# Summing attention's denominators on TensorE over both key tiles, without pair additions on GpSimd

## The chip, the cores and the metric

The kernel runs on one core of one Trainium2 chip. The metric is the device time of one execution in microseconds, as the median of the runs shown; less is better. One further execution was taken by the hardware profiler, and all rows below come from it.

## The reference

Four images of 128 channels and 16 x 16 pixels go through a convolutional attention layer and then, as 4 x 256 tokens of 128 numbers, through an attention layer of 8 heads of 16 numbers and a layer of 8 experts, of which two are chosen per token. The change concerns the middle one. Cut to what matters:

```python
def _L1_attn_ref(x, Wk, Wq, Wv):
    k = (x @ Wk).reshape(B, N, H, -1)
    q = (x @ Wq).reshape(B, N, H, -1)
    v = (x @ Wv).reshape(B, N, H, -1)
    scores = jnp.einsum('bnhd,bmhd->bnmh', k, q) / jnp.sqrt(jnp.asarray(dk, x.dtype))
    attn = jax.nn.softmax(scores, axis=-2)
    out = jnp.einsum('bnmh,bmhd->bnhd', attn, v)
    return out.reshape(B, N, -1)
...
t = _to_tokens(x)
t = t + _L1_attn_ref(_ln_t(t), L1_attn_Wk, L1_attn_Wq, L1_attn_Wv)
t = t + _L1_ffn_ref(_ln_t(t), L1_ffn_gate_w, L1_ffn_w1, L1_ffn_b1, L1_ffn_w2, L1_ffn_b2)
```

The softmax runs over the 256 keys m. The kernel sums the products with the values and the denominators separately and divides last.

## The kernel before, in words

Each engine has its own program in one order written by hand, and semaphores tie the programs together. Channels lie on the 128 partitions, tokens along the row. The 1,024 tokens are worked on in two halves of 512 tokens, which are two images each.

The attention runs in **units** u = 0 to 7: image b = u // 2, and g = u % 2 for the even or the odd heads, so a unit has four heads j. Units 0 to 3 are the first half (p = 0), units 4 to 7 the second (p = 1). The 256 keys of an image are two tiles, mt = 0 and 1, of 128 partitions. A unit goes through these steps:

- `scores(u, s)` on TensorE (L899, L900): for each head j a strip of 32 rows of the array, four float32r matmuls of 256 columns each, alternating between the two lines. In the first half a slot s holds two heads, in the second one.
- `exps(u, s)` on ScalarE (L431): the exponentials of a slot go to the tile `probs`, and `prob_ready` counts the slots.
- `pair(u, s)` on GpSimd (L329): the exponentials of the two key tiles are added to each other into the tile `pairs`; `paired` counts the slots.
- `attend(u, 0)` on TensorE (L913): the products with the values `vpad`, for each key tile and head one float32 matmul of 128 rows on 32 columns of the array, strip j. The order goes round the four strips, and then on to the next key tile.
- `attend(u, 1)` on TensorE (L919): the denominators, one matmul per head of a block of ones with `pairs`, into the other half of the same PSUM bank; `pv_done` counts the units.
- `attend(b)` on VectorE (L633 to L638), once per two units: reciprocal, product, and addition to the layer's input.

Each float32 matmul stands in the trace as two passes, so L913 has 16 records per unit and L919 has 8.

In the first half TensorE's program is one sequence, into which the layer norm of the second half of the tokens is woven (`norm_mean(1)` L816, `norm_var(1)` L823, `norm_spread(1)` L832). Between its variance and its spread VectorE computes the inverse root in `norm_rstd` (L573 to L580): eleven small instructions, one after the other.

```python
            for u in range(4):
                if u == 0:
                    norm_mean(1)
                if u == 1:
                    norm_var(1)
                if u == 2:
                    norm_spread(1)
                if u < 3:
                    for s in range(SLOTS[0]):
                        scores(u + 1, s)
                attend(u, 0)
                attend(u, 1)
            project(1, 0)
```

In the second half the units 4 to 7 stand between the steps n of the experts: `scores` of a unit at n = 14, 17, 20 and 23, `attend` three steps later and, for unit 7, at n = 24. Around them `up(n)` (L949 to L953) and `down(n - 3)` (L963 to L965) run on TensorE, the activation `gelu` (L455) and the high halves of the weights (L407) on ScalarE, the splits of the activations (L691, L693) and the weighing (L708) on VectorE, and the low halves of the weights (L317) and the additions of the experts' outputs (L337) on GpSimd. ScalarE loads a function table when it changes between exponentials and gelu.

Of the kernel before, what the change touches and what calls it, by code (L numbers as in the profile page):

```python
# [20 lines left out]
TOK = H * W  # L21
# [21 lines left out]
def hybrid_program(nc, x_in, x_kh_in_dram, convw, convb, bv, gamma, attw, gate, w12, b1, b2, consts, out):  # L43
# [6 lines left out]
    with ExitStack() as ctx:  # L50
        def sb(name, shape, dt=f32):
            return ctx.enter_context(nc.sbuf_tensor(name, shape, dt))

        def sem(name):
            return ctx.enter_context(nc.semaphore(name))
# [52 lines left out]
        vpad = sb("vpad", [128, T // 128, HEADS, 32])  # L108

        nmx = sb("nmx", [128, 2, T // 128, 128])  # L110
        probs = sb("probs", [128, 2, 4, 2, TOK])
        pairs = sb("pairs", [128, 2, 4, TOK])
        att = sb("att", [128, 2, TOK])


# [16 lines left out]
        PS = ctx.enter_context(nc.psum_tensor("PS", [128, 8, 512], f32))  # L132
# [21 lines left out]
        v_done, v_ready, vzero = sem("v_done"), sem("v_ready"), sem("vzero")  # L154
        raw_done, max_ready, q1_ready = sem("raw_done"), sem("max_ready"), sem("q1_ready")
        nmT_done, nmT_ready = sem("nmT_done"), sem("nmT_ready")
        score_done, prob_ready, paired, pv_done = sem("score_done"), sem("prob_ready"), sem("paired"), sem("pv_done")
        rcp_ready, att_ready, t2_ready = sem("rcp_ready"), sem("att_ready"), sem("t2_ready")

        logits_done, x2h_ready, x2l_ready = sem("logits_done"), sem("x2h_ready"), sem("x2l_ready")  # L160
# [11 lines left out]
        def cols(p):  # L172
            return slice(p * HALF, (p + 1) * HALF)
# [5 lines left out]
        SCORE_SLOTS = [[(0, 1), (2, 3)], [(4,), (5,), (6,)]]  # L179
        PV_BANK = [6, 7, 7, 7]  # L180

        SLOTS = [4 // len(RAW_SLOTS[p][0]) for p in range(NHALF)]

        def slots_before(p, n):

            return 4 * sum(SLOTS[:p]) + n * SLOTS[p]
# [39 lines left out]
        def scores_unit(n):  # L226

            u, rest = divmod(n - SCORES, UNIT_STEPS)
            return 4 + u if rest == 0 and 0 <= u < 4 else None

        def attend_unit(n):

            return LAST_UNIT if n == ATTEND_LAST else scores_unit(n - UNIT_STEPS) if n < ATTEND_LAST else None
# [69 lines left out]
        @block.gpsimd  # L303
        def _(pool):
            nc.gpsimd.memset(vpad[:, :, :, :], 0.0).then_inc(vzero, 1)
            nc.gpsimd.memset(nmx[:, :, :, :], 0.0).then_inc(vzero, 1)

            for q in range(KQ):
                pool.wait_ge(crcp_ready, q + 1)
                a = A[:, q * K4:(q + 1) * K4, :, :].rearrange("p k j v -> p (k j) v")  # L310
                nc.gpsimd.tensor_tensor(a, a, crcp[:, q, :].unsqueeze(2).broadcast_to([128, K4 * J, W]), ALU.mult)\
                    .then_inc(A_ready, 1)

            def low_weights(k, s, n):

                pool.wait_ge((whi1_ready, whi2_ready)[n], k + 1)
                nc.gpsimd.tensor_tensor(wst[s][2 * n + 1][:, :], raw[s][:, n * HID:(n + 1) * HID],  # L317
                                        wst[s][2 * n][:, :].bitcast(f32), ALU.subtract)\
                    .then_inc((wlo1_ready, wlo2_ready)[n], 1)

            def pair(u, s):

                p = u // 4
                w = len(SCORE_SLOTS[p][0])
                pool.wait_ge(prob_ready, slots_before(p, u % 4) + s + 1)
                if u >= 2:
                    pool.wait_ge(pv_done, u - 1)
                a = probs[:, u % 2, w * s:w * s + w, :, :]
                nc.gpsimd.tensor_tensor(pairs[:, u % 2, w * s:w * s + w, :], a[:, :, 0, :], a[:, :, 1, :], ALU.add)\  # L329
                    .then_inc(paired, 1)  # L330

            def accumulate(k, s, p):

                pool.wait_ge(part_ready, k + 1)
                if not (isinstance(k, int) and k == 0):
                    pool.wait_ge(acc_done, k)
                nc.gpsimd.tensor_tensor(t2[:, cols(p)], t2[:, cols(p)], part[:, s, :], ALU.add).then_inc(acc_done, 1)  # L337

            for k in range(2):
                low_weights(k, k, 0)  # L340
                low_weights(k, k, 1)
            for u in range(4):
                for s in range(SLOTS[0]):
                    pair(u, s)

            for n in range(MT * FREE - MT):
                if scores_unit(n):
                    for s in range(SLOTS[1]):
                        pair(scores_unit(n), s)
                k = n // MT  # L350
                if k and n % MT == 0:
                    low_weights(k + 1, (k + 1) % 2, 0)
                if k and n % MT == MT - 1:
                    low_weights(k + 1, (k + 1) % 2, 1)
                if n >= WEIGH_LAG and n % MT == 0:
                    k = (n - WEIGH_LAG) // MT
                    accumulate(k, k % 2, k // E)

            with pool.Fori(FREE // 2, VISITS // 2) as i:
                for s in range(2):  # L360
                    low_weights(2 * i + s, s, 0)
                    low_weights(2 * i + s, s, 1)
                    accumulate(2 * i + s - 3, 1 - s, 1)
            for k in range(VISITS - 3, VISITS):
                accumulate(k, k % 2, 1)
# [410 lines left out]
        def _(pe):  # L776
            mm = nc.tensor.matmul
# [7 lines left out]
            for b in range(B):  # L785
                for kt in range(2):
                    i = 2 * b + kt
                    toks = x_kh[:, i * 128:(i + 1) * 128]
                    last = mm(PS[:, 4 + i // 4, (i % 4) * C:(i % 4 + 1) * C], toks, convw_sb[:, QK:QK + C],
                              start=True, stop=True)  # L790
# [59 lines left out]
            def head_rows(j):  # L850
                return slice(32 * j, 32 * j + 32)
# [48 lines left out]
                        last = mm(o, q1[g][rows, m], kl[g][rows, tok], start=False, stop=True)  # L900
                last.then_inc(score_done, 1)

            def attend(u, sums):

                b, g, p = u // 2, u % 2, u // 4
                if not sums:
                    pe.wait_ge(prob_ready, slots_before(p, u % 4 + 1))
                    if g == 0 and b >= 1 and PV_BANK[b] == PV_BANK[b - 1]:
                        pe.wait_ge(t2_ready, b)

                    for mt in range(2):
                        for j in range(4):
                            mm(PS[head_rows(j), PV_BANK[b], 0:TOK], vpad[:, 2 * b + mt, 2 * j + g, :],  # L913
                               probs[:, u % 2, j, mt, :], start=(g == 0 and mt == 0), stop=(g == 1 and mt == 1),
                               skip_group_check=True)
                else:
                    pe.wait_ge(paired, slots_before(p, u % 4 + 1))
                    for j in range(4):
                        last = mm(PS[head_rows(j), PV_BANK[b], TOK:2 * TOK], ones_par[:, g, :],  # L919
                                  pairs[:, u % 2, j, :], start=False, stop=(g == 1), skip_group_check=True)  # L920
                    last.then_inc(pv_done, 1)

            def logits(p):
                pe.wait_ge(xn_ready, NHALF + p + 1)
# [66 lines left out]
# [7 lines that stand above are left out]
                if u < 3:  # L998
                    for s in range(SLOTS[0]):
                        scores(u + 1, s)  # L1000
                attend(u, 0)
                attend(u, 1)
            project(1, 0)
            project(1, 1)
            norm_mean(2)
# [6 lines left out]
            for n in range(MT * FREE):  # L1012
                for t, s in raw_slots(n):
                    raw_scores(t, s)
                if n == RAW0 + RAW_STEPS:
                    max_transpose(1)
                if scores_unit(n):
                    for s in range(3):
                        scores(scores_unit(n), s)
                up(n, n // MT, n % (2 * MT))  # L1020
                if scores_unit(n):
                    scores(scores_unit(n), 3)
                for p in range(NHALF):
                    g = n - GATING[p]
                    if g == G_LOGITS:
                        logits(p)
                    if g == G_ROWS:
                        comb_rows(p)
                if n == NORM:
                    norm_mean(3)  # L1030
                if n >= LAG:
                    down(n - LAG, (n - LAG) // MT, (n - LAG) % (2 * MT))
                if attend_unit(n):
                    attend(attend_unit(n), 0)
                    attend(attend_unit(n), 1)
                if n == NORM + 1:
                    norm_var(3)
                if n == NORM + 2:
                    norm_spread(3)
# [55 lines left out]
```

## Time and profile before

| | |
|---|---|
| median of 3 runs | 250.94 us (250.66 to 252.25) |
| the profiled execution | 250.82 us |
| its span, first to last instruction | 249.0 us |
| mean granted TensorE clock | 0.894 |
| busy: TensorE, VectorE | 73%, 72% of the span |
| busy: ScalarE, GpSimd | 47%, 40% |

The profiled execution has 1.82 us around its span. A busy share is a mean over stages that are limited by different things. In the rows, a start is counted in microseconds from the first instruction. PE is TensorE, DVE VectorE, ACT ScalarE and POOL GpSimd. The granted clock is a share of 2.4 GHz; 0.50 is the lower level, 1.2 GHz.

### The profile page before, as it was taken

Reading aid. Unit: us, or ns where it says so; the run is one execution under the profiler, and the core shown is the slowest. Engines: PE = TensorE matmul, PEld = TensorE weight load, DVE = VectorE, ACT = ScalarE, POOL = GpSimd, SP = SyncE. Lnnn points to the kernel's source line nnn. Section 1 sums busy time; section 2 is a strip of 40 time slices with the busy share of each in tenths; the row PEclk is TensorE's granted clock in tenths of the full one; section 3 lists DMA queues with packets and bytes.
Section 4 is the critical chain, followed back from the end, with each engine's and each line's share of the span. In section 5 each row is a group of like instructions: output and inputs, shape, how many; then the busy total and the mean of one; then the engine's idle time right before and its main releaser. Section 6 shows DMA issues by size and latency. Waiting matters only on the chain.

```text
span 249.0 us, 3392 instructions
## 1 busy us (share of the span) xinstructions
PE 181.3 (73%) x1188; PEld 119.3 (48%) x1188; DVE 178.9 (72%) x302; ACT 117.3 (47%) x176; POOL 99.3 (40%) x82
## 2 busy tenths in 40 slices
PE   3930495846957769999798899696849669678682
PEld 0620353424534356666465565375637447356350
DVE  0593034388375687898747774969999999999992
ACT  0534010500543348977798869242457356336420
POOL 6038300000484000124679656524427463747424
PEclk9975566875699979999999889979999999999998
DMA  5715910000000000048202200202202590221001
GB/s 173 275 45 168 255 41 0 0 1 3 0 0 3 1 0 0 3 171 252 85 0 88 84 1 3 84 0 86 87 0 86 161 322 28 85 84 42 0 0 42
DMA packets 9855, 17.17 MB, mean 69 GB/s; under 512 B 2016, under 2 KB 4448, under 8 KB 9840
## 3 DMA queue, kind: packets, MB, share of 16 engines
q1 hardware_dynamic: 8768, 16.62, 20.7%
q10 hardware_dynamic: 1072, 0.35, 0.6%
q8 instruction: 9, 0.15, 0.2%
q14 instruction: 6, 0.05, 0.1%
HBM read 15.37 MB, written 1.61 MB: 68 GB/s over the span
## 4 chain that ended last, share of the span: by engine, by line
PE 33%; DVE 30%; issue 15%; ACT 9%; DMA 5%; POOL 4%; SPq 1%; POOLq 1%; DVEq 0%; ACTq 0%
DVE hh L691 8%; DVE nmx L620 4%; DVE hl L693 4%; PE PS L949 4%; PE PS L963 3%; POOL pairs L329 3%; DMA combB<-x_kh 3%; PE PS L950 3%; PE PS L953 3%; PE PS L965 2%; PE PS L964 2%; DVE part L708 2%; PE PS L816 2%; PE PS L840 2%; DMA combB<-attn_scratch 2%
## 5 line engine op out<-in xcount | busy, mean ns | idle before, releaser
L693 DVE TENSOR_TENSOR hl<-G,hh 128x512 fp32r<-128x512 f32 x64 | 62.7, 979 | 5.5 <-ACT G L455 3.6
L455 ACT ACTIVATE G<-PS,b_sb 128x512 f32<-128x512 f32 x48 | 32.9, 687 | 26.7 <-PE PS L953 26.6
L691 DVE CAST hh<-G 128x512 fp32r<-128x512 f32 x50 | 33.2, 663 | 13.8 <-ACT G L455 13.8
L329 POOL TENSOR_TENSOR pairs<-probs 128x256 f32<-128x256 f32 (+1 forms) x24 | 22.0, 951 | 47.8 <-ACT probs L431 47.8
L317 POOL TENSOR_TENSOR wst_w2l<-raw,wst_w2h 128x512 fp32r<-128x512 f32 x16 | 23.3, 1458 | 41.4 <-ACT wst_w2h L407 41.4
L963 PE MATMUL PS<-hh,wst_w2h 128*128 128x512 f32 x64 | 28.8, 449 | 13.9 <-DVE hl L693 11.3
L317 POOL TENSOR_TENSOR wst_w1l<-raw,wst_w1h 128x512 fp32r<-128x512 f32 x16 | 23.6, 1473 | 29.2 <-ACT wst_w1h L407 29.1
L337 POOL TENSOR_TENSOR t<-t,part 128x512 f32<-128x512 f32 x16 | 23.3, 1457 | 14.9 <-DVE part L708 14.7
L949 PE MATMUL PS<-x2h,wst_w1h 128*128 128x512 f32 x64 | 28.2, 440 | 0.6 <-ACT G L455 0.5
L964 PE MATMUL PS<-hh,wst_w2l 128*128 128x512 f32 x64 | 25.8, 403 | 0.0
L965 PE MATMUL PS<-hl,wst_w2h 128*128 128x512 f32 x64 | 25.8, 403 | 0.0
L950 PE MATMUL PS<-x2h,wst_w1l 128*128 128x512 f32 x64 | 25.6, 400 | 0.0
L953 PE MATMUL PS<-x2l,wst_w1h 128*128 128x512 f32 x64 | 25.4, 397 | 0.0
L431 ACT ACTIVATE probs<-PS 128x512 f32<-128x512 f32 (+1 forms) x24 | 16.1, 739 | 19.6 <-PE PS L900 19.6
L963 PEld LDWEIGHTS PS<-hh,wst_w2h 128*128 128x128 f32 x64 | 12.1, 190 | 24.8 <-DVE hl L693 16.7
L620 DVE TENSOR_REDUCE nmx<-PS 128x2 f32<-128x512 f32 (+1 forms) x24 | 19.7, 859 | 0.7 <-PE PS L870 0.7
L455 ACT ACTIVATE G<-PS,b1c 128x512 f32<-128x512 f32 x16 | 11.0, 689 | 16.5 <-PE PS L953 12.3
L806 PE MATMUL PS<-combB 128*128 128x256 f32 x16 | 7.0, 595 | 12.6 <-DMA combB<-attn_scratch 12.6
L949 PEld LDWEIGHTS PS<-x2h,wst_w1h 128*128 128x128 f32 x64 | 12.2, 191 | 6.8 <-issue 2.6
L870 PE MATMUL PS<-qs,kh 32*128 32x256 f32 x64 | 11.3, 390 | 5.7 <-DVE nmx L620 3.3
L965 PEld LDWEIGHTS PS<-hl,wst_w2h 128*128 128x128 f32 x64 | 12.4, 193 | 2.9
L953 PEld LDWEIGHTS PS<-x2l,wst_w1h 128*128 128x128 f32 x64 | 12.3, 192 | 2.9
(93 smaller groups left out, 294.1 us busy)
## 6 DMA issues: line engine op xcount, KB each, us to landing
raw<-w SPq DMA_DIRECT2D x16, 512.0 KB, 3.3
combB<-comb_rows SPq DMA_DIRECT2D x16, 256.0 KB, 5.2
attn_scratch<-combB SPq DMA_DIRECT2D x4, 256.0 KB, 2.0
combB<-attn_scratch SPq DMA_DIRECT2D x4, 256.0 KB, 4.8
x_sb<-x SPq DMA_DIRECT2D x2, 256.0 KB, 3.1
combB<-x_kh SPq DMA_DIRECT2D x1, 512.0 KB, 6.7
out<-t SPq DMA_DIRECT2D x2, 256.0 KB, 2.0
attw_sb<-attw SPq DMA_DIRECT2D x1, 320.0 KB, 7.3
```

The costliest lines, as they stand in the source:

```text
L317: nc.gpsimd.tensor_tensor(wst[s][2 * n + 1][:, :], raw[s][:, n * HID:(n + 1) * HID], wst[s][2 * n][:, :].bitcast(f32), ALU.subtract)\
L329: nc.gpsimd.tensor_tensor(pairs[:, u % 2, w * s:w * s + w, :], a[:, :, 0, :], a[:, :, 1, :], ALU.add)\
L455: nc.scalar.activation(G[:, s % GR, :], PS[:, U_BANK[s % 2], :], ACT.Gelu, bias=bias)\
L620: nc.vector.tensor_reduce(cols16, PS[:, banks[0]:banks[0] + w, :].rearrange("p b (g m) -> p b g m", g=2), AX.X, ALU.max, negate=True).then ...
L691: nc.vector.tensor_copy(hh[s % HR][:, :], G[:, s % GR, :]).then_inc(hh_ready, 1)
L693: nc.vector.tensor_tensor(hl[s % HR][:, :], G[:, s % GR, :], hh[s % HR][:, :].bitcast(f32), ALU.subtract)\
L949: mm(o, w[0][:, ms], x2h[:, cols(p)], start=True, stop=False)
L950: mm(o, w[1][:, ms], x2h[:, cols(p)], start=False, stop=False)
L953: mm(o, w[0][:, ms], x2l[:, cols(p)], start=False, stop=True).then_inc(up_done, 1)
L963: mm(o, w[2][:, ms], hh[s % HR][:, :], start=(m == 0), stop=False)
L964: mm(o, w[3][:, ms], hh[s % HR][:, :], start=False, stop=False)
L965: mm(o, w[2][:, ms], hl[s % HR][:, :], start=False, stop=(m == MT - 1)).then_inc(down_done, 1)
```

## The change

The additions on GpSimd and the tile `pairs` go. TensorE sums the denominators over both key tiles of `probs` itself: eight matmuls per unit in place of four. Products and sums are written together, and the order is now by head: for one strip j both key tiles, products and sums in turn, then the next strip. The wait for a unit's exponentials becomes one wait for each slot.

```diff
-        pairs = sb("pairs", [128, 2, 4, TOK])
...
-            def pair(u, s):
-
-                p = u // 4
-                w = len(SCORE_SLOTS[p][0])
-                pool.wait_ge(prob_ready, slots_before(p, u % 4) + s + 1)
-                if u >= 2:
-                    pool.wait_ge(pv_done, u - 1)
-                a = probs[:, u % 2, w * s:w * s + w, :, :]
-                nc.gpsimd.tensor_tensor(pairs[:, u % 2, w * s:w * s + w, :], a[:, :, 0, :], a[:, :, 1, :], ALU.add)\
-                    .then_inc(paired, 1)
...
-            for u in range(4):
-                for s in range(SLOTS[0]):
-                    pair(u, s)
-
             for n in range(MT * FREE - MT):
-                if scores_unit(n):
-                    for s in range(SLOTS[1]):
-                        pair(scores_unit(n), s)
...
-            def attend(u, sums):
+            def attend(u):
 
                 b, g, p = u // 2, u % 2, u // 4
-                if not sums:
-                    pe.wait_ge(prob_ready, slots_before(p, u % 4 + 1))
-                    if g == 0 and b >= 1 and PV_BANK[b] == PV_BANK[b - 1]:
-                        pe.wait_ge(t2_ready, b)
-
+                if g == 0 and b >= 1 and PV_BANK[b] == PV_BANK[b - 1]:
+                    pe.wait_ge(t2_ready, b)
+                w = len(SCORE_SLOTS[p][0])
+                for j in range(4):
+                    if j % w == 0:
+                        pe.wait_ge(prob_ready, slots_before(p, u % 4) + j // w + 1)
                     for mt in range(2):
-                        for j in range(4):
-                            mm(PS[head_rows(j), PV_BANK[b], 0:TOK], vpad[:, 2 * b + mt, 2 * j + g, :],
-                               probs[:, u % 2, j, mt, :], start=(g == 0 and mt == 0), stop=(g == 1 and mt == 1),
-                               skip_group_check=True)
-                else:
-                    pe.wait_ge(paired, slots_before(p, u % 4 + 1))
-                    for j in range(4):
+                        mm(PS[head_rows(j), PV_BANK[b], 0:TOK], vpad[:, 2 * b + mt, 2 * j + g, :],
+                           probs[:, u % 2, j, mt, :], start=(g == 0 and mt == 0), stop=(g == 1 and mt == 1),
+                           skip_group_check=True)
                         last = mm(PS[head_rows(j), PV_BANK[b], TOK:2 * TOK], ones_par[:, g, :],
-                                  pairs[:, u % 2, j, :], start=False, stop=(g == 1), skip_group_check=True)
-                    last.then_inc(pv_done, 1)
+                                  probs[:, u % 2, j, mt, :], start=False, stop=(g == 1 and mt == 1),
+                                  skip_group_check=True)
+                last.then_inc(pv_done, 1)
```

In the changed kernel L913 becomes L894, L919 becomes L897, and the scores are L880 and L881. The last matmul of unit 1's scores and unit 0 on TensorE, before (`x7` stands for seven more of the same; `cst` holds the block of ones, and the numbers are rows x columns):

```order
L900 MATMUL PS<-kl,q 128x256
L913 MATMUL PS<-probs,vpad 32x256 [waits prob_ready]
L913 MATMUL PS<-probs,vpad 32x256 x7
L919 MATMUL PS<-pairs,cst 32x256 [waits paired]
L919 MATMUL PS<-pairs,cst 32x256 x3
L823 MATMUL PS<-cst,sq 128x1 [waits sq_ready]
```

The same place in the changed kernel, up to the third strip (the rest of unit 0 goes on in the same way, and L804, the variance, follows):

```order
L881 MATMUL PS<-kl,q 128x256
L894 MATMUL PS<-probs,vpad 32x256 [waits prob_ready]
L897 MATMUL PS<-probs,cst 32x256
L894 MATMUL PS<-probs,vpad 32x256
L897 MATMUL PS<-probs,cst 32x256
L894 MATMUL PS<-probs,vpad 32x256
L897 MATMUL PS<-probs,cst 32x256
L894 MATMUL PS<-probs,vpad 32x256
L897 MATMUL PS<-probs,cst 32x256
L894 MATMUL PS<-probs,vpad 32x256 [waits prob_ready]
```

Four matmuls of one strip now stand together, and a second wait stands between the second strip and the third. On GpSimd, from the low halves of the second expert's weights on, before:

```order
L317 TENSOR_TENSOR wst_w1l<-raw,wst_w1h 128x512 [waits whi1_ready]
L317 TENSOR_TENSOR wst_w2l<-raw,wst_w2h 128x512 [waits whi2_ready]
L329 TENSOR_TENSOR pairs<-probs 128x512 [waits prob_ready] x4
L329 TENSOR_TENSOR pairs<-probs 128x512 [waits pv_done,prob_ready] x4
L317 TENSOR_TENSOR wst_w1l<-raw,wst_w1h 128x512 [waits whi1_ready]
```

And in the changed kernel:

```order
L316 TENSOR_TENSOR wst_w1l<-raw,wst_w1h 128x512 [waits whi1_ready]
L316 TENSOR_TENSOR wst_w2l<-raw,wst_w2h 128x512 [waits whi2_ready]
L316 TENSOR_TENSOR wst_w1l<-raw,wst_w1h 128x512 [waits whi1_ready]
L316 TENSOR_TENSOR wst_w2l<-raw,wst_w2h 128x512 [waits whi2_ready]
```

GpSimd has nothing left to do in the first half's attention.

## Rows read from the trace of the kernel before

**Rows 1.** The page: busy time of each engine; the chain's shares by engine

```profile
PE 181.3 (73%) x1188; PEld 119.3 (48%) x1188; DVE 178.9 (72%) x302; ACT 117.3 (47%) x176; POOL 99.3 (40%) x82
...
PE 33%; DVE 30%; issue 15%; ACT 9%; DMA 5%; POOL 4%; SPq 1%; POOLq 1%; DVEq 0%; ACTq 0%
```

**Rows 2.** The chain that ended last, 76 to 84 us: start, length, what

```profile
77.36 2.68 POOL pairs L329 x2
...
80.08 0.68 PE PS L919 x8
```

**Rows 3.** Timeline of GpSimd, 66 to 74 us: start, length, engine, line, instruction

```profile
68.48 2.50 POOL L329 TENSOR_TENSOR pairs<-probs 128x512 f32<-128x512 f32 x2 [0.75 <-ACT probs L431]
71.33 2.48 POOL L329 TENSOR_TENSOR pairs<-probs 128x512 f32<-128x512 f32 x2 [0.35 <-ACT probs L431]
```

**Rows 4.** Timeline of VectorE, 69 to 74 us

```profile
69.54 0.16 DVE L573 TENSOR_SCALAR nv<-PS 128x4 f32<-128x4 f32 x1 [2.71 <-PE PS L823]
69.74 1.28 DVE L574 TENSOR_SCALAR ny<-nv 128x4 int32<-128x4 int32 x1
...
71.45 1.17 DVE L580 SCALAR_TENSOR_TENSOR ny<-na,ny 128x4 f32<-128x4 f32 x1
72.65 1.18 DVE L578 TENSOR_TENSOR na<-ny 128x4 f32<-128x4 f32 x1
```

**Rows 5.** Timeline of VectorE, 86 to 90 us: the first and last of the eleven

```profile
87.17 0.16 DVE L573 TENSOR_SCALAR nv<-PS 128x4 f32<-128x4 f32 x1 [1.81 <-PE PS L823]
...
89.15 0.16 DVE L580 SCALAR_TENSOR_TENSOR ny<-na,ny 128x4 f32<-128x4 f32 x1
```

**Rows 6.** Timeline of TensorE's matmuls, 67 to 81 us

```profile
67.02 1.07 PE L913 MATMUL PS<-probs,vpad 128*32 128x256 f32 x16
67.91 0.61 PE L919 MATMUL PS<-pairs,cst 128*32 128x256 f32 x8
68.45 1.05 PE L823 MATMUL PS<-cst,sq 128*128 128x1 f32 x8
...
70.14 1.07 PE L913 MATMUL PS<-probs,vpad 128*32 128x256 f32 x16
...
74.87 0.65 PE L832 MATMUL PS<-cst,ny 128*128 128x128 f32 x4 [3.19 <-DVE ny L580]
75.45 0.42 PE L899 MATMUL PS<-kh,qs 32*128 32x256 f32 x4
75.67 0.31 PE L900 MATMUL PS<-kl,q 32*128 32x256 f32 x4
...
75.91 0.31 PE L900 MATMUL PS<-kl,q 32*128 32x256 f32 x4
76.15 1.07 PE L913 MATMUL PS<-probs,vpad 128*32 128x256 f32 x16
...
78.24 1.07 PE L913 MATMUL PS<-probs,vpad 128*32 128x256 f32 x16 [0.59 <-ACT probs L431]
...
80.65 1.98 PE L840 MATMUL PS<-xn,attw_sb 128*128 128x512 f32 x4
```

**Rows 7.** Timeline of ScalarE, 76 to 79 us: unit 3's exponentials

```profile
76.25 1.94 ACT L431 ACTIVATE probs<-PS 128x1024 f32<-128x1024 f32 x2 [4.08 <-PE PS L900]
```

**Rows 8.** The chain that ended last, 133 to 145 us

```profile
133.86 1.00 PE PS L913 x16
134.86 0.43 PE PS L919 x8
...
143.07 1.87 PE PS L913 x16
```

**Rows 9.** Timeline of TensorE and VectorE, 155 to 160 us

```profile
155.98 0.61 PE L919 MATMUL PS<-pairs,cst 128*32 128x256 f32 x8
...
158.14 1.75 DVE L633 RECIPROCAL att<-PS 128x256 f32<-128x256 f32 x1
```

**Rows 10.** One window: length; busy time per engine; granted clock, DMA share, GB/s

```profile
141.60:145.00 3.40, 3.40 (x23) 1.65 (x27) 0.72 (x2) 3.10 (x5) 2.19 (x4) 0.50 0.33 133
```

More of the change, by code:

```diff
@@ L156, in hybrid_program @@
         nmT_done, nmT_ready = sem("nmT_done"), sem("nmT_ready")
-        score_done, prob_ready, paired, pv_done = sem("score_done"), sem("prob_ready"), sem("paired"), sem("pv_done")
+        score_done, prob_ready, pv_done = sem("score_done"), sem("prob_ready"), sem("pv_done")
         rcp_ready, att_ready, t2_ready = sem("rcp_ready"), sem("att_ready"), sem("t2_ready")
@@ L1000, in _ @@
                         scores(u + 1, s)
-                attend(u, 0)
-                attend(u, 1)
+                attend(u)
             project(1, 0)
@@ L1033, in _ @@
                 if attend_unit(n):
-                    attend(attend_unit(n), 0)
-                    attend(attend_unit(n), 1)
+                    attend(attend_unit(n))
                 if n == NORM + 1:
```

## The prediction

> **What bounds the kernel now.** I read the busy times first. No engine fills the span: TensorE and VectorE are both busy for just over 70% of it, GpSimd for 40% [rows 1]. The chain of work that ended last passes from engine to engine, and GpSimd has only 4% of it [rows 1]. So a share of busy time cannot tell what GpSimd's pair additions are worth; one has to go to the two places where they run.
>
> The first place is the attention of the first half, from 67 to 81 us. There the chain runs through the additions themselves: the last two, 2.68 us, release the sums of unit 3, and these release the reciprocal [rows 2]. Unit 3's products with the values had started at 78.24, but its sums only at 80.08, and the next projection at 80.65 [rows 2, 6].
>
> A second effect of the additions lies further up in the same stretch and shows in no row of GpSimd's own. VectorE works there on the inverse root of the second half's variance: eleven instructions on 128x4 numbers. Between the first at 69.54 and the transposes at 74.87 that wait for the result lie 5.33 us [rows 4, 6]. The same eleven instructions take 2.14 us at 87.17, from 0.16 us each, while no addition runs [rows 5]. Three of them are long in the first stretch: 1.28, 1.17 and 1.18 us [rows 4]. GpSimd runs additions from 68.48 to 70.98 and from 71.33 to 73.81 [rows 3], and each long instruction ends as an addition does: 69.74 + 1.28 = 71.02, 71.45 + 1.17 = 72.62 (halfway through the second pair of additions), 72.65 + 1.18 = 73.83. So the additions hold up VectorE, VectorE holds up the transposes, and these stand on TensorE ahead of unit 3's scores [rows 6]. That is the larger part of what the change can give.
>
> The second place is the second half's attention, between the first matmuls of the experts, from 122 to 157 us. GpSimd is in no wait of TensorE that matters there: after the products of unit 4 the sums follow at once on the chain [rows 8]. In units 4 and 5 products and sums are themselves on the chain; units 6 and 7 are not, because VectorE starts the last reciprocal at 158.14, 1.55 us after the sums end at 156.59 [rows 9].
>
> **The change part by part.** *What is removed.* All 24 additions, and the waits for them. In the second half I count this at nothing: the low halves of the weights, which stand behind the additions on GpSimd, wait for ScalarE's high halves. In the first half it gives the two things above.
>
> *What is added.* Each unit has 8 products with values as before, and 8 sums where there were 4. A float32 matmul runs as two passes. At the full clock, four passes, one in each 32-column strip of the array, go side by side: the 16 passes of the products start at 67.02 and the sums at 67.91, so four sets of four take 0.89 us, 0.22 each [rows 6]. Before, a unit needs 6 sets, 1.32 us. After, it needs 8, 1.76 us, 0.44 more, if the strips still run side by side.
>
> *What is moved.* This condition is the crux. Before, the order goes round the four strips; after, it gives all eight passes of one strip and then those of the next. If TensorE started matmuls strictly in the order of the program, the strips would follow each other. The rows on the scores speak against that. The scores' 16 matmuls are written strip by strip too, four in a row for each strip of 32 rows, and alternate between two lines; yet four of the first line start at 75.45, four of the second at 75.67, and the whole 16 are through before the products start at 76.15, 0.70 us later [rows 6]. The Trainium skill says otherwise (TensorE: Matmul & The Clock Gate, section The mechanism): matmuls keep the program's order in start and end, and only weight loads are pulled ahead. By that rule the time of the rival called strictly in order, below, would come out; the trace does not agree with it for strips of rows, since the 16 matmuls do not start in their order. The products themselves are evidence for strips of columns, but shallow: each has its two passes one behind the other in the program, and still a set holds one pass of each strip.
>
> How far ahead TensorE can look is what no row shows. In the scores the fourth strip starts with 12 matmuls ahead of it in the program. After, it has 24 passes ahead. I take full overlap, as the nearest row shows it, and keep the other end as a rival. The same page gives TensorE's queue 64 entries (its table of specifications); a unit's 32 passes with a weight load each would just fill it, and by that figure the sum below stands; no row shows the length.
>
> *The first half, step by step.* Unit 0 starts at 67.02 and is 0.44 longer, so the variance starts at 68.45 + 0.44 = 68.89. VectorE's first instruction follows 1.09 later as now [rows 4, 6], at 69.98, and with 2.14 and 0.06 for the hand-over the transposes could start at 72.18. TensorE gets there later: unit 1 at 68.89 + 1.69 = 70.58, and 1.43 + 0.44 after that, at 72.45. That is 2.42 earlier than 74.87. Unit 3's scores follow 0.58 later at 73.03, unit 2's products 0.70 after that at 73.73, and ScalarE's exponentials 0.80 after the scores' start, from 73.83 to 75.77 (they take 1.94) [rows 6, 7]. Unit 2 keeps TensorE until 73.73 + 1.76 = 75.49. Unit 3's first two strips go then, the other two 0.05 behind the exponentials, at 75.82; with 1.87 the next projection starts at 77.69. It is 80.65 now: **-2.96 us**. What stands behind it (reciprocal, mean, variance, projections) keeps its order and its lengths, so it moves as a whole.
>
> *The second half.* Units 4 and 5 are on the chain [rows 8]. Unit 4 costs +0.44. Unit 5 falls in the one stretch where the granted clock is at the lower level, 0.50 from 141.6 to 145.0 [rows 10]; its products take 1.87 on the chain against unit 4's 1.00, so two more sets cost 0.88 there. Units 6 and 7 together cost 0.88 against the slack of 1.55: nothing. The second half's attention now waits for the exponentials slot by slot, four waits in place of one; behind such a wait stand the rest of the unit and the next matmuls of the experts. The exponentials belong to a unit that was finished three steps earlier, so I count nothing; the bound is 0.05 a wait, as at 78.24.
>
> *The sum.* Unit 5 as now: -2.96 + 0.44 + 0.88 = -1.64. Whether the low stretch comes again, no row tells. TensorE is busy in all of its 3.40 us [rows 10], so at the full level these take half: 1.7 us at most are to be had. In that case -2.96 + 0.44 + 0.44 - 1.7 = -3.78. The profiled execution took 250.82 us, its span 249.0 and 1.82 around it; that is 0.12 under the median of the three runs, 250.94. So the ends are 249.2 and 247.0. I take **248.3**, a little nearer to the first, which is what the row shows.
>
> **Rivals.** *The queue is too short (slower).* Let a unit take a us from its first pass until the next unit could start. Then the projection of the first half starts at 67.02 + 4a + 1.69 + 1.28 + three gaps of 0.11 (1.43 less the 1.32 of the passes) = 70.32 + 4a, against 80.65, and units 4 and 5 add 2(a - 1.32): in all 6a - 12.97; units 6 and 7 add what 2(a - 1.32) exceeds the slack of 1.55. The gain is gone from a = 2.15 on. If two strips run at a time, a = 16 x 0.22 = 3.52: the first half loses 3.75, units 4 and 5 4.4, units 6 and 7 4.4 less 1.55, so +11.0: **261.8**. Between, at a = 2.5, it is 250.82 + 2.03 + 0.81 = 253.7. For it: nothing in the trace has 24 passes ahead. Against: 12 are no obstacle.
>
> *Strictly in order.* a = 32 x 0.22 = 7.04: +17.8, +11.4 and +9.9, about **290**. The scores' rows and the products' two passes speak against it.
>
> *The additions were not what held VectorE up.* Then the transposes come at 69.98 + 5.33 - 0.44 + 0.44 = 75.31, the exponentials end at 78.63, the projection is at 80.55, 0.10 earlier than now, and units 4 and 5 add 0.88 to 1.32: about **251.8**. Against it stand the three ends that coincide and the 2.14 us of the later stretch.
>
> **Chances.** The measurement tells a change from none from about 1%, here 2.5 us. Full overlap: 0.73, of which half is over 1% faster (the low stretch goes) and half within it. Too short a queue: 0.16, of which 0.13 slower by over 1% and 0.03 within. Strictly in order: 0.06. VectorE not held up by the additions: 0.05, within 1%. So faster 0.36, within 1% 0.44, slower 0.20. The range reaches from 246.5, half a microsecond under the lower end, to 253.7, where the short queue has a = 2.5; beyond lie about 0.16.
>
> **What will show it.** In the changed kernel the 32 passes of a unit should start in eight sets 0.22 apart, both lines mixed and the strips level with each other; if they come strip after strip, the prediction is wrong and the time is far above the range. The eleven small instructions of VectorE should all be near 0.16 us, the transposes should wait for TensorE's own order and not for VectorE, and the projection should start near 77.7 us. In the second half, look at whether the granted clock falls near unit 5: that decides between 249.2 and 247.0. If the first half is 3 us shorter and the end is not, something behind 81 us kept its own time, and the step "moves as a whole" fails.

## The result and the profile after

The changed kernel is slower: 267.75 us in the median of 10 runs (264.72 to 268.96) against 250.14 us of the kernel before (247.87 to 252.25, 10 runs). The ratio is 1.070, with a 95% interval from 1.065 to 1.075. Medians here and below take every run, ratios only those within 1.5% of the fastest run of the same kernel. The profiled execution took 266.0 us, its span 264.2 us, at a mean granted clock of 0.901 (before 0.894).

The page after, its busy times and the chain's shares by engine, answers to [rows 1]:

```profile
PE 205.4 (78%) x1252; PEld 134.7 (51%) x1252; DVE 171.9 (65%) x302; ACT 117.1 (44%) x176; POOL 79.1 (30%) x58
...
PE 44%; DVE 27%; issue 13%; ACT 7%; DMA 5%; POOL 1%; SPq 1%; DVEq 1%; POOLq 0%; ACTq 0%
```

GpSimd has lost its 24 additions, and with them nearly all of its place on the chain (4% before). TensorE has 64 more records, the passes of 32 more sums, and 24 us more of busy time; its share of the chain goes from 33% to 44%.

Where that comes from is seen in TensorE's timeline after, 65 to 87 us, which answers to [rows 6] (L894 products, L897 sums, L804 variance, L813 transposes, L821 projection):

```profile
65.89 0.62 PE L894 MATMUL PS<-probs,vpad 128*32 128x256 f32 x2
66.35 0.59 PE L897 MATMUL PS<-probs,cst 128*32 128x256 f32 x2
66.78 0.62 PE L894 MATMUL PS<-probs,vpad 128*32 128x256 f32 x4
67.21 0.62 PE L897 MATMUL PS<-probs,cst 128*32 128x256 f32 x4
67.67 0.62 PE L894 MATMUL PS<-probs,vpad 128*32 128x256 f32 x4
...
69.46 0.59 PE L894 MATMUL PS<-probs,vpad 128*32 128x256 f32 x2
69.89 0.59 PE L897 MATMUL PS<-probs,cst 128*32 128x256 f32 x2
70.42 1.05 PE L804 MATMUL PS<-cst,sq 128*128 128x1 f32 x8
...
76.63 0.65 PE L813 MATMUL PS<-cst,ny 128*128 128x128 f32 x4
77.21 0.42 PE L880 MATMUL PS<-kh,qs 32*128 32x256 f32 x4
...
86.01 1.98 PE L821 MATMUL PS<-xn,attw_sb 128*128 128x512 f32 x4
```

Read the counts. Before, a set of four passes started every 0.22 us and the 16 products of a unit stood in one group. Now the first two groups hold two passes each: one strip alone for 0.89 us, which is four of its eight passes. From 66.78 the groups hold four, which is two strips side by side: the second half of one and the first half of the next. Two passes of a strip lie between 66.35 and 66.78, so a step is 0.216 us. At the end, from 69.46, one strip is alone again. So strip j + 1 starts when strip j is at its fifth pass, and a unit takes 4 + 3 x 4 + 4 = 20 steps, 4.3 us, in place of eight. From unit 0's start to the variance it is 4.53 us; less the hand-over of 0.11, a unit takes a = 4.42 us.

VectorE after, 71 to 78 us (the first two and the last of the eleven small instructions, then the first that reads the transposes), answers to [rows 4]:

```profile
71.51 0.16 DVE L554 TENSOR_SCALAR nv<-PS 128x4 f32<-128x4 f32 x1 [5.67 <-PE PS L804]
71.70 0.17 DVE L555 TENSOR_SCALAR ny<-nv 128x4 int32<-128x4 int32 x1
...
73.49 0.16 DVE L561 SCALAR_TENSOR_TENSOR ny<-na,ny 128x4 f32<-128x4 f32 x1
77.31 0.69 DVE L568 TENSOR_TENSOR xn<-dev,PS 128x512 f32<-128x512 f32 x1 [3.66 <-PE PS L813]
```

The eleven take 2.14 us, as foreseen. GpSimd has no instruction between 60 and 90 us. But the transposes come at 76.63, three microseconds after the result is there, with no wait in their row: they stand behind unit 1 in TensorE's own order.

The chain of work that ended last, 82 to 88 us after, answers to [rows 2]: no GpSimd, but groups of four passes from end to end, and two where the last strip is alone.

```profile
84.32 0.46 PE PS L894 x4
84.78 0.43 PE PS L897 x4
85.21 0.43 PE PS L894 x2
85.64 0.45 PE PS L897 x2
86.11 1.77 DVE att L614
```

In the second half the last reciprocal now waits for TensorE, which answers to [rows 9]; VectorE after, 168 to 176 us:

```profile
174.37 1.76 DVE L614 RECIPROCAL att<-PS 128x256 f32<-128x256 f32 x1 [3.35 <-PE PS L897]
```

One window after around unit 5, which answers to [rows 10] (length; busy PE, PEld, DVE, ACT, POOL; granted clock; DMA share; GB/s): the mean of 0.76 holds a stretch of the lower clock level there again.

```profile
150.00:157.00 7.00, 7.00 (x37) 3.25 (x36) 1.12 (x2) 3.15 (x5) 2.97 (x2) 0.76 0.22 77
```

The two traces side by side give the loss by place, us (the last reciprocal is that of units 6 and 7):

| from, to | before | after | difference |
|---|---|---|---|
| start, unit 0 | 67.02 | 65.89 | -1.13 |
| unit 0, projection | 13.63 | 20.12 | +6.49 |
| projection, unit 4 | 53.14 | 53.14 | 0.00 |
| unit 4, last reciprocal | 24.35 | 35.22 | +10.87 |
| last reciprocal, end of span | 90.86 | 89.83 | -1.03 |

The sum is 15.2, the difference of the profiled executions (266.0 - 250.82). The first row is no part of the change: in the six profiles with the scores of before unit 0 starts anywhere from 65.89 to 67.72. Of the last row, 0.96 us comes before the next transposes, L832 (after L813): 12.12 us at a granted 0.86 before, 11.16 us at 0.96 after. That the change itself makes this difference is not shown.

### The profile page after: what moved, and what is told of

Same layout as the page of the kernel before. It is cut to its first block, busy times and chain, and to the rows that moved or that the text cites. A ratio compares the mean times of both kernels' runs of the same rounds, so it can differ in the third digit from the quotient of the medians.

```text
span 264.2 us, 3476 instructions
## 1 busy us (share of the span) xinstructions
PE 205.4 (78%) x1252; PEld 134.7 (51%) x1252; DVE 171.9 (65%) x302; ACT 117.1 (44%) x176; POOL 79.1 (30%) x58
## 4 chain that ended last, share of the span: by engine, by line
PE 44%; DVE 27%; issue 13%; ACT 7%; DMA 5%; POOL 1%; SPq 1%; DVEq 1%; POOLq 0%; ACTq 0%
DVE hh L672 8%; PE PS L894 7%; PE PS L897 7%; DVE nmx L601 4%; PE PS L928 3%; DMA combB<-x_kh 3%; DVE hl L674 3%; PE PS L932 2%; PE PS L929 2%; ACT G L436 2%; DVE part L689 2%; PE PS L942 2%; DMA combB<-attn_scratch 2%; PE PS L821 2%; PE PS L944 2%
## 5 line engine op out<-in xcount | busy, mean ns | idle before, releaser
L674 DVE TENSOR_TENSOR hl<-G,hh 128x512 fp32r<-128x512 f32 x64 | 59.1, 924 | 5.5 <-ACT G L436 3.6
L316 POOL TENSOR_TENSOR wst_w1l<-raw,wst_w1h 128x512 fp32r<-128x512 f32 x16 | 24.2, 1511 | 91.1 <-ACT wst_w1h L388 91.1
L672 DVE CAST hh<-G 128x512 fp32r<-128x512 f32 x50 | 32.3, 646 | 21.2 <-ACT G L436 21.1
L316 POOL TENSOR_TENSOR wst_w2l<-raw,wst_w2h 128x512 fp32r<-128x512 f32 x16 | 24.7, 1544 | 63.9 <-ACT wst_w2h L388 63.8
L894 PE MATMUL PS<-probs,vpad 128*32 128x256 f32 x128 | 25.0, 397 | 0.0
L897 PE MATMUL PS<-probs,cst 128*32 128x256 f32 x128 | 24.5, 385 | 0.0
L614 DVE RECIPROCAL att<-PS 128x256 f32<-128x256 f32 x4 | 7.0, 1756 | 12.1 <-PE PS L897 12.1
```

The source lines that it names most:

```text
L672: nc.vector.tensor_copy(hh[s % HR][:, :], G[:, s % GR, :]).then_inc(hh_ready, 1)
L674: nc.vector.tensor_tensor(hl[s % HR][:, :], G[:, s % GR, :], hh[s % HR][:, :].bitcast(f32), ALU.subtract)\
```

## The experiments

Three theories were set against each other.

- **A, four for a strip.** Each strip of the array holds four passes with their weights, one that runs and three that wait. A fifth for the same strip stops the whole line of the program, also for strips that are free, until the first of the four is through.
- **B, one short queue.** Three passes wait in all, whichever strip they are for.
- **C, going back.** A pass that returns to PSUM columns which its strip wrote earlier (products, sums, products again) stops the line, and the number of passes is not what counts.

### e1_four: the same passes, four of a strip together

```diff
-                for j in range(4):
-                    if j % w == 0:
-                        pe.wait_ge(prob_ready, slots_before(p, u % 4) + j // w + 1)
-                    for mt in range(2):
+                for mt in range(2):
+                    for j in range(4):
+                        if mt == 0 and j % w == 0:
+                            pe.wait_ge(prob_ready, slots_before(p, u % 4) + j // w + 1)
```

> The changed kernel with the order by key tile first: for each key tile, strip by strip, products and then sums, so that four passes of one strip stand together where the changed kernel has eight. Theory A (a strip holds four passes, one running and three waiting; a fifth stops the whole line): all four strips start level, eight sets of 0.22 us, 1.7 us per unit; the rest of the prediction's sum then holds, 1.6 to 3.8 us faster than before (ratio 0.985 to 0.994). Theory B (only three passes may wait in all, whatever their strip): the strips start 0, 0, 2 and 3 sets late, eleven sets, 2.4 us per unit, and the time is 1 to 3 us above before. Theory C (a pass that goes back to the PSUM columns of an earlier pass of its strip stops the line): eight sets as in A.

Measured: 244.8 us in the median of 6 runs, before 249.99 us in 17 runs; ratio 0.986, interval 0.980 to 0.993. It is faster than both kernels, than the one before by under 2%. TensorE's timeline of this kernel, 66 to 77 us:

```profile
66.19 0.66 PE L894 MATMUL PS<-probs,vpad 128*32 128x256 f32 x8
66.64 0.64 PE L897 MATMUL PS<-probs,cst 128*32 128x256 f32 x8
67.08 0.65 PE L894 MATMUL PS<-probs,vpad 128*32 128x256 f32 x8
67.51 0.65 PE L897 MATMUL PS<-probs,cst 128*32 128x256 f32 x8
68.09 1.05 PE L804 MATMUL PS<-cst,sq 128*128 128x1 f32 x8
...
71.68 0.65 PE L813 MATMUL PS<-cst,ny 128*128 128x128 f32 x4
```

Groups of eight, two passes of each of four strips, every 0.44 us: the four strips are level and a unit has its eight sets. From unit 0 to the variance it is 1.90 us, 1.79 without the hand-over. TensorE has as many records as in the changed kernel, 1,252, and as many waits, so the order of the two loops alone decides between 1.79 and 4.42 us a unit. Against B: when the fourth strip starts its first pass, three strips have three passes each behind their running one, nine in all.

### e2_round: all products round the strips, then all sums

```diff
+                for mt in range(2):
+                    for j in range(4):
                         ...  # wait and products, as in e1_four
+                for mt in range(2):
+                    for j in range(4):
                         last = mm(...)  # sums
```

> The changed kernel with the order of before: round the four strips for the products of each key tile, then round the strips for the sums of each key tile; two passes of a strip stand together. Theories A, B and C all expect eight level sets, 1.7 us per unit, and a time 1.6 to 3.8 us under before. If it is as slow as the changed kernel, the order is not the cause, but the added passes are.

Measured: 246.1 us in the median of 6 runs, ratio 0.990 (0.984 to 0.995). Two passes of a strip together are as good as four: unit 0 starts at 67.72 and the variance at 69.59, 1.87 us, and the projection follows unit 0 by 10.64 us (e1_four 10.74). The intervals do not part the two versions.

### e3_six: six passes of a strip together

```diff
                 for j in range(4):
                     for mt in range(2):
                         ...  # products
+                        if mt == 0:
+                            mm(...)  # sums
+                mt = 1
+                for j in range(4):
+                    last = mm(...)  # sums
```

> The changed kernel with six passes of a strip together (products and sums of the first key tile, products of the second), strip by strip, and then the sums of the second key tile round the strips. Theory A: each strip starts two sets after the one before it, 0, 0.43, 0.86 and 1.3 us, fourteen sets, 3.0 us per unit, about 7 us above before. Theory C: the fifth pass of a strip goes back to the columns of the first, so each strip starts four sets after the one before it, 0, 0.86, 1.7 and 2.6 us, as in the changed kernel.

Measured: 256.3 us in one run. TensorE's timeline of this kernel, unit 0 (L894 products, L898 and L903 sums):

```profile
66.30 0.62 PE L894 MATMUL PS<-probs,vpad 128*32 128x256 f32 x2
66.76 0.38 PE L898 MATMUL PS<-probs,cst 128*32 128x256 f32 x1
66.76 0.40 PE L894 MATMUL PS<-probs,vpad 128*32 128x256 f32 x1
66.97 0.38 PE L898 MATMUL PS<-probs,cst 128*32 128x256 f32 x1
67.00 0.56 PE L894 MATMUL PS<-probs,vpad 128*32 128x256 f32 x2
67.22 0.38 PE L898 MATMUL PS<-probs,cst 128*32 128x256 f32 x1
67.22 0.56 PE L894 MATMUL PS<-probs,vpad 128*32 128x256 f32 x2
```

The first strip has its two products at 66.30 and its sums at 66.76. At 66.76 a product of the next strip starts beside them; the third strip follows at 67.22 and the fourth at 67.69, 0.46 apart. With six together the next strip starts when the one before is at its third pass, with eight at its fifth: from five on, n passes together cost n - 4 steps a strip, as A has it. By C the line would have stood at the fifth pass, which goes back to the columns of the first, until the fourth was through, and the strips would have been four steps apart.

### e4_unread: GpSimd's additions put back beside e1_four's order

TensorE sums over both key tiles as in e1_four. GpSimd makes the pair additions as before, and nobody reads their results; only the next exponentials into the same buffer wait for them.

```diff
+            for u in range(4):
+                for s in range(SLOTS[0]):
+                    pair(u, s)
...
+                    act.wait_ge(paired, slots_before((u - 2) // 4, (u - 2) % 4 + 1))
```

> The first of these kernels with GpSimd's pair additions put back, though nobody reads them (the exponentials of unit u wait until those of unit u - 2 have been read). If the additions held VectorE up, the eleven small instructions of the inverse root take some 5 us again instead of 2.2, the transposes wait for them, and the time is 2 to 3 us above the first of these kernels, at 0 to 1 us above before. If VectorE's delay had another cause, the two kernels take the same time.

Measured: 248.93 us in the median of 12 runs, widely spread (246.2 to 254.98); ratio 0.990 to the kernel before (0.986 to 0.995), e1_four 0.986 (0.980 to 0.993). The profiled spans are 244.4 and 242.8 us. The ratios do not part the two kernels, and the expected 0 to 1 us above before did not come; the place tells them apart. Timeline of this kernel, 69 to 75 us:

```profile
70.73 2.49 POOL L329 TENSOR_TENSOR pairs<-probs 128x512 f32<-128x512 f32 x2 [1.43 <-ACT probs L432]
70.75 1.27 DVE L580 SCALAR_TENSOR_TENSOR na<-na,nv 128x4 f32<-128x4 f32 x1
72.06 1.18 DVE L581 SCALAR_TENSOR_TENSOR ny<-na,ny 128x4 f32<-128x4 f32 x1
73.30 0.65 PE L833 MATMUL PS<-cst,ny 128*128 128x128 f32 x4 [1.79 <-DVE ny L581]
```

Two of the eleven instructions are long again, 1.27 and 1.18 us against 0.16, and each ends as an addition does: the second at 73.24, the two additions at 73.22. The transposes wait 1.79 us for VectorE, and start 7.35 us after unit 0 (65.95); in e1_four it is 5.49. So the additions do hold VectorE up, though no one on the path needs their results. The Trainium skill (SBUF — State Buffer, section Who interferes with whom) has the two engines share a port pair: a VectorE instruction with two inputs in SBUF contends with a GpSimd instruction that reads SBUF. The trace agrees: both long ones here have two such inputs. Before, L574 with its single input was long as well, 1.28 us [rows 4], so two inputs are not needed for the delay.

### b1_eight_rows and b2_four_rows: does it hold for strips of rows

Both are the kernel before with the scores of the first half computed twice, the second time over the same numbers. In b1_eight_rows the eight float32r matmuls of a strip stand together; in b2_four_rows the order goes round the strips with four, and then again.

```diff
 b1_eight_rows, for each head, behind its four matmuls
+                    for mt in range(2 if p == 0 else 0):
+                        ...
+                        mm(o, qs[g][rows, m], kh[g][rows, tok], start=True, stop=False)
+                        last = mm(o, q1[g][rows, m], kl[g][rows, tok], start=False, stop=True)
 b2_four_rows, scores_twice(u)
+                for rep in range(2):
+                    for j in range(4):
+                        ...  # the four matmuls
```

> The kernel before, with the first half's scores computed twice, the second time right behind the first for each head: eight matmuls of one strip of 32 rows stand together where there were four. Nothing else is changed, the result is the same. Theory A (a strip holds four, the fifth stops the line), if it holds for strips of rows too: in unit 3 the strips start 0, 0.43, 0.86 and 1.28 us after the first, twenty sets of 0.107 us, and unit 3's scores take about 2.2 us to the products' start where they took 0.70. Its rival, that strips of rows look further ahead than strips of columns: the strips stay level, eight sets, about 1.1 us.

> The same doubled scores in the other order: four matmuls of each strip round all four strips, and then the same again (the unit waits for both slots of banks at its start). Same number of matmuls as in the kernel with eight together. Theory A: the strips are level, eight sets, about 1.1 us from the scores' start to the products' start in unit 3. If doubling itself costs the time, it takes as long as with eight together.

Measured, one run each beside 248.96 us of the kernel before: 267.91 us for b1_eight_rows, 251.37 us for b2_four_rows. TensorE's timeline of b1_eight_rows, unit 2's scores; unit 3's, from 88.25 to 93.33, take the same 5.08 us (L899, L900 the first time, L904, L905 the second):

```profile
79.40 0.57 PE L899 MATMUL PS<-kh,qs 32*128 32x256 f32 x1
...
80.42 0.41 PE L904 MATMUL PS<-kh,qs 32*128 32x256 f32 x1
80.43 0.58 PE L899 MATMUL PS<-kh,qs 32*128 32x256 f32 x1
...
81.45 0.58 PE L899 MATMUL PS<-kh,qs 32*128 32x256 f32 x1
...
82.48 0.58 PE L899 MATMUL PS<-kh,qs 32*128 32x256 f32 x1
...
84.48 1.08 PE L918 MATMUL PS<-probs,vpad 128*32 128x256 f32 x8
```

And of b2_four_rows, unit 3's scores:

```profile
75.57 0.42 PE L916 MATMUL PS<-kh,qs 32*128 32x256 f32 x4
75.80 0.31 PE L917 MATMUL PS<-kl,q 32*128 32x256 f32 x4
...
76.85 1.07 PE L931 MATMUL PS<-probs,vpad 128*32 128x256 f32 x16
```

In b1_eight_rows a new strip starts as the one before begins its fifth matmul (80.42 and 80.43), as A has it. C would give the same here, since this fifth matmul writes the columns of the first again; e3_six speaks against C, but for strips of columns. In b2_four_rows the same work starts four at a time and takes 1.28 us to the products, against 5.08. Part of that ratio is the clock: b1_eight_rows ran this stretch at 1.2 GHz (below), so neither its 5.08 us, where 2.2 were expected, nor its total is a price of the order alone. Unit 0's scores run mostly at the lower level in both: there they take 5.08 us (62.72 to 67.80) and 1.95 us (61.95 to 63.90). That is 2.6 to 1, beside A's 20 sets to 8.

## Why the prediction was wrong

The forecast was 248.3 us, in a range from 246.5 to 253.7; 267.75 lies far above. **The step that failed** is "I take full overlap, as the nearest row shows it": it put a unit at 1.76 us, 0.44 more than before, and a unit took 4.42, 3.10 more. The scores were the nearest row, and they were read by the number of passes ahead in the program (12 against 24). What counts is how many stand together for one strip: four in the scores, two in the unit of before, eight after. It was not its distance in the program that kept the fourth strip out of reach; the first strip's fifth pass closed the line. "12 are no obstacle" was true and did not bear on it.

**The rival "the queue is too short"** named the mechanism, but for its price I took two strips at a time throughout, a = 3.52. The first and the last half strip run alone, so it is 20 steps and not 16. Its own formula with the measured a = 4.42 gives: 6a - 12.97 = 13.55, and 2(a - 1.32) - 1.55 = 4.65, less 0.87 because unit 3 follows unit 2 directly and its first strip overlaps with unit 2's last (four steps). In all +17.3, or 268.1 us on the profiled execution of before. The profiled execution after took 266.0; the 2.1 us between them are the first and the last row of the table, which the formula does not hold. By place: 3.30 + 4a - 0.87 = 20.11 from unit 0 to the projection, measured 20.12; 2 x 3.10 + 4.65 = 10.85 from unit 4 to the last reciprocal, measured 10.87. That the range ended at a = 2.5 followed from the small chance put on this rival; no row bounded it there.

**The rule on order.** The Trainium skill (TensorE: Matmul & The Clock Gate, section The mechanism) has matmuls start and end strictly in the program's order, and a reorder window 64 deep for weight loads. The runs do not agree with the first where strips are used: in e3_six passes of the next strip start ahead of older ones of the first, so the order can hold within a strip only. Nor was 64 the limit that showed: how far ahead the engine gets was set by four passes for a strip. The remark that "a unit's 32 passes with a weight load each would just fill it" fell with this.

**What held.** The other terms are seen in e1_four, which has the sets that the prediction assumed.

- *The additions hold VectorE up.* Predicted: the transposes 5.43 us after unit 0, the projection 10.67. Measured in e1_four: 5.49 (71.68 - 66.19) and 10.74 (76.93). e4_unread takes 1.86 of the 2.36 gained on the transposes back. After itself had the short instructions too, but the passes of unit 1 had pushed the transposes beyond them.
- *Moves as a whole.* Projection to unit 4 is 53.14 us before, 53.14 after and 53.07 in e1_four.
- *Units 4 and 5, and the low stretch.* The case -3.78 had +0.44 + 0.44 - 1.7 = -0.82 here. In e1_four unit 4 to the last reciprocal is 23.68 us, 0.67 less than 24.35, and the clock does not fall near unit 5. From unit 0 to the last reciprocal the two profiles differ by 2.89 + 0.07 + 0.67 = 3.63 us, beside the forecast's 3.78. By its ratio e1_four as a whole is 3.4 us under 250 (1.8 to 5.1). Its profiled execution is 6.2 us under that of before, because 0.83 from the start of unit 0 and 1.74 behind the last reciprocal come on top, which the sum did not have. The window of e1_four there:

```profile
138.50:142.00 3.50, 3.50 (x40) 2.14 (x39) 1.06 (x3) 2.90 (x5) 0.53 (x1) 1.00 0.40 145
```

- *Units 6 and 7 cost nothing.* In e1_four the last reciprocal has no wait for TensorE in its row; after, the slack is gone, as the formula had it.

```profile
153.68 1.75 DVE L614 RECIPROCAL att<-PS 128x256 f32<-128x256 f32 x1
```

Why the clock falls near unit 5 in before and after and not in e1_four is open. Nor is the low stretch simply gone: from the transposes behind the last reciprocal to the end, e1_four has a granted 0.94 and before 0.99. VectorE is busy for 71.75 of those 77.96 us in e1_four, and the same stretch of before took 78.74; the slower clock did not make it longer there.

## What to carry to other kernels

When matmuls are packed into strips of the array, go round the strips with at most four passes of one strip together (a float32 matmul is two); from the fifth on, every further one delayed the other strips by a step here. To tell how far an engine looks ahead, ask what the limit is counted by, the whole program or one strip, and count the nearest row in that way. An addition that no one waits for can still be on the path, through the engine that it holds up.

## What the runs showed of the hardware

Four passes for a strip is the number in strips of columns (float32, 128 rows): with two or four together the strips are level, with six the next one starts two steps later (0.46 us), with eight four steps later (0.89 us). In strips of rows (float32r, 32 rows) the next strip also starts at the fifth of eight (80.42 and 80.43), but no run there had five to seven together. Each pass has a weight load of its own, so the runs do not tell whether the limit is four passes or eight instructions, nor where the waiting ones are kept.

The clock in b1_eight_rows was not expected. Its windows over the first half's attention, columns as above:

```profile
62.00:76.00 14.00, 14.00 (x82) 11.20 (x84) 2.03 (x3) 4.71 (x5) 3.81 (x3) 0.50 0.00 0
76.00:96.00 20.00, 20.00 (x144) 14.89 (x140) 4.99 (x15) 4.11 (x5) 6.35 (x5) 0.50 0.00 1
```

TensorE was busy without a gap for 34 us, and the granted clock stayed at the lower level, 1.2 GHz, throughout. In b2_four_rows, with the same matmuls in the other order, it was busy for less of the first stretch and had a granted 0.95 in it; in the kernel before, 10.81 of the 14 us and 0.84. The window of b2_four_rows:

```profile
62.00:76.00 14.00, 10.50 (x171) 7.54 (x174) 6.41 (x14) 6.33 (x7) 7.51 (x6) 0.95 0.01 1
```

After had no gap either around the attention of units 6 and 7, and stayed at the full level:

```profile
163.00:173.50 10.50, 10.50 (x70) 5.80 (x70) 2.90 (x5) 4.12 (x6) 4.71 (x3) 1.00 0.14 51
```

In b1_eight_rows mostly one or two strips of 32 rows worked at a time, in after mostly one or two strips of 128 rows by 32 columns. Whether that is the cause wasn't tried, and b1_eight_rows and b2_four_rows are one run each. In b1_eight_rows, at least, a TensorE that the profile shows as busy throughout was no sign that the clock would rise.
